# Smooth-quantised layers of a decoder block: first layer by pairs of chunks, last root ahead of tile copies, second layer's copies and roundings spread over other engines

**Profiler page.** The page is one execution under the profiler, slowest core; times in us unless marked ns, Lnnn a source line. Parts: engine busy times, 40 slices in busy tenths (PEclk is TensorE's granted clock), DMA queues, the critical chain, the costliest instruction groups (busy, mean ns, idle before and its releaser), DMA issues.

```text
span 163.0 us, 3447 instructions; the slowest of 8 cores (160.7 to 163.2 us)
## 1 busy us (share of the span) xinstructions
PE 146.7 (90%) x1257; PEld 102.8 (63%) x1259; DVE 120.3 (74%) x250; ACT 102.2 (63%) x210; POOL 78.5 (48%) x113
## 2 busy tenths in 40 slices
PE   7979999999999999999987989989679999999900
PEld 2438787688878877777754655556337677767400
DVE  0054677759688699899867888897679598979782
ACT  4063488162235337645388897799789989886541
POOL 1000699980953076351802981633527585853600
PEclk9999999999999999999999999999999999999995
DMA  4999897000003122300000990000000000000003
GB/s 97 223 310 300 288 367 309 5 4 0 0 8 84 48 50 92 122 0 4 0 0 6 284 394 35 0 6 0 0 0 4 0 0 0 6 0 0 0 0 129
DMA packets 3094, 12.92 MB, mean 79 GB/s; under 512 B 731, under 2 KB 775, under 8 KB 2183
## 3 DMA queue, kind: packets, MB, share of 16 engines
q1 hardware_dynamic: 3079, 12.72, 24.4%
HBM read 12.17 MB, written 0.55 MB: 78 GB/s over the span
## 4 chain that ended last, share of the span: by engine, by line
PE 69%; DVE 9%; ACT 7%; DMA 6%; POOL 4%; issue 2%; SPq 0%; DVEq 0%; POOLq 0%
PE ps L1377 17%; PE ps L1708 12%; DMA raw<-in_wq 6%; PE ps L1695 5%; PE ps L1510 5%; PE ps L1595 3%; PE ps L1576 3%; PE ps L1449 3%; POOL w L770 3%; PE ps L1520 2%; PE ps L1390 2%; ACT gu L478 2%; PE ps L1488 2%; PE ps L1427 2%; PE ps L1620 2%
## 5 line engine op out<-in xcount | busy, mean ns | idle before, releaser
L713 POOL TENSOR_TENSOR rot<-qkv,tab 128x128 f32<-128x128 f32 x32 | 16.9, 558 | 26.4 <-ACT qkv L472 26.4
L656 ACT ACTIVATE ps<-ps,ratio_cols 128x256 f32<-128x256 f32 x49 | 19.2, 452 | 2.5 <-PE ps L1708 1.9
L1708 PE MATMUL ps<-x2T_hi,gu 128*128 128x256 f16 x88 | 20.4, 275 | 0.2 <-ACT x2T_hi L647 0.2
L1708 PE MATMUL ps<-x2T_lo,gu 128*128 128x256 f16 x88 | 20.2, 273 | 0.0
L478 ACT ACTIVATE gu<-ps 128x512 f16<-128x512 f32 x22 | 12.3, 596 | 6.9 <-PE ps L1390 6.9
L1377 PE MATMUL ps<-wqkv_hi,xT_hi 128*128 128x512 f32 x40 | 16.5, 413 | 0.0
L1377 PE MATMUL ps<-wqkv_lo,xT_hi 128*128 128x512 f32 x40 | 15.9, 397 | 0.0
L1377 PE MATMUL ps<-wqkv_hi,xT_lo 128*128 128x512 f32 x40 | 14.7, 391 | 0.0
L1595 PE MATMUL ps<-ident 128*128 128x512 f16 x57 | 14.4, 379 | 0.0
L819 POOL TENSOR_SCALAR h_hi<-h 128x256 fp32r<-128x256 f32 x11 | 9.8, 887 | 9.5 <-DVE h L1265 9.5
L472 ACT ACTIVATE qkv<-ps 128x512 f32<-128x512 f32 x12 | 7.2, 597 | 11.3 <-PE ps L1377 10.9
(11 more groups left out here) (212 smaller groups left out, 371.7 us busy)
## 6 DMA issues: line engine op xcount, KB each, us to landing
ratio_rows<-down_ratios SPq DMA_DIRECT2D x2, 1024.0 KB, 8.3
xb<-in_x SPq DMA_DIRECT2D x2, 512.0 KB, 13.3
raw<-in_wq SPq DMA_DIRECT2D x1, 1024.0 KB, 9.5
raw<-in_wk SPq DMA_DIRECT2D x1, 1024.0 KB, 13.2
raw<-in_wv SPq DMA_DIRECT2D x1, 1024.0 KB, 15.6
wo_raw<-in_wo SPq DMA_DIRECT2D x1, 1024.0 KB, 17.7
mask<-in_masks SPq DMA_DIRECT2D x1, 1024.0 KB, 19.6
w<-in_w SPq DMA_DIRECT2D x2, 512.0 KB, 3.6
```

The costliest lines, as they stand in the source:

```text
L656: nc.scalar.activation(part, part, ACT.Copy, scale=ratio(k * GU_TILES + it + (NI if kind == "up" else 0)))\
L713: nc.gpsimd.tensor_tensor(rot[:, i], x, f, ALU.mult).then_inc(s["rot_a"], 1)
L1708: step = nc.tensor.matmul(bank(kind, it, k)[:, 0:OWN], m["gu"][:, it if kind == "gate" else NI + it, k * P:(k + 1) * P], part[:, k, :], st ...
```

**Timings so far.**

| What | Value |
|---|---|
| median of 3 runs (lowest, highest) | 165.32 us (165.25, 165.33) |
| profiled execution: own time, span of slowest core | 165.08 us, 163.2 us |
| granted clock of the cores in it | 0.982 to 0.992 |
| busy share of the span: PE, DVE, ACT, POOL | 90%, 74%, 63%, 48% |
| chain that ended last, share by engine | PE 69%; DVE 9%; ACT 7%; DMA 6%; POOL 4% |
| last projection of the attention ends (PE L1520) | 80.6 us from the span's start |
| five tile copies of ScalarE behind it (L478) | 80.87 to 83.64 us |
| first of the FFN's matmuls (L1708) | 122.33 us |

**Task.**

```python
x = layernorm(x + attn(x))            # q, k, v projections, rotary, decayed linear attention in chunks of 128, RMS norm, @ Wo
x = layernorm(x + quantised(x, w, v)) # below
x = layernorm(x + ffn(x))             # 4-bit weights: gate, up, silu * up, down (1408 wide), RMS norm

def _smooth_quant_linear(x, w):
    s = jnp.sqrt(jnp.maximum(amax_x, EPS) / jnp.maximum(amax_w, EPS))   # amax over tokens / outputs, by feature
    s = jnp.maximum(s, EPS)
    xs = x / s
    ws = w * s
    x_scale = jnp.maximum(jnp.max(jnp.abs(xs), axis=-1, keepdims=True), EPS) / QMAX
    w_scale = jnp.maximum(jnp.max(jnp.abs(ws), axis=-1, keepdims=True), EPS) / QMAX
    x_q = jnp.clip(jnp.round(xs / x_scale), -QMAX, QMAX)
    w_q = jnp.clip(jnp.round(ws / w_scale), -QMAX, QMAX)
    return x_q @ w_q.T * x_scale * w_scale.T

def _expert_forward(xe, guw, dw):     # xe 512x512, guw 512x512, dw 512x256
    h = _smooth_quant_linear(xe, guw)
    gate, up = jnp.split(h, 2, axis=-1)
    a = jax.nn.silu(gate) * up
    return _smooth_quant_linear(a, dw)
```

**Modification.** The first layer's eight chunks are taken as four pairs in the order w01, x01, w23, x23: one maximum and one inverse by pair, the scales one column at a time. VectorE multiplies w 0 and w 1 in one operation that reads a second copy of the row from PSUM (`w_row_too`); GpSimd has x 0, x 1, w 2, w 3, x 2. ScalarE rounds four chunks, GpSimd three, VectorE one. The first matmul group is split in two by output chunks. The last chunk's root is issued behind two tile copies where it was behind five, its normalisation is cut in halves, and the smoothing root stands ahead of two copies where it stood behind them. In the second layer GpSimd rounds the first half of v, VectorE copies out `aq` and `v_scale`, ScalarE `vq0` and `vq1`; `own_joined(0)` comes before the smoothing columns, two tiles move to a new place "late", and the number of matmuls in several `keep_clock` calls changes.

```diff
--- before.py
+++ after.py
...
-QUANTISED = [("w", c) for c in range(NC)] + [("x", c) for c in range(NC)]
-FOR_FIRST = NC + 1
+QUANTISED = [("w", 0), ("w", 1), ("x", 0), ("x", 1), ("w", 2), ("w", 3), ("x", 2), ("x", 3)]
 TURNED_EARLY = (0, NC - 2)
 BY_GROUP = (0, NC - 1)
-ON_VECTOR = (6, 7)
-ON_POOL = 5
+ON_SCALAR = (0, 1, 2, 3)
+ON_VECTOR = (6,)
+ON_POOL = (5, 4, 7)
 for _n, (_of, _c) in enumerate(QUANTISED):
     BANK_OF[f"{_of}q{_c}"] = 2 + _n % 4
...
@@ -113,17 +113,17 @@
 BESIDE = {}
 for _place, _count in (
         [((1, 1), 2), ((1, 2), 1), ((1, 4), 1), ((2, 1), 2), ((NC - 1, 1), 2), ((NC - 1, "group1"), 1),
-         ((NC - 1, 3), 5)]
-        + [(("expert", 0), 2), (("expert", 1), 2), (("expert", 2), 1), (("expert", 3), 1), (("expert", 4), 2), (("expert", 5), 5),
-           (("expert", 6), 5), (("expert", 7), 1)]):
+         ((NC - 1, 3), 2), ((NC - 1, 4), 1)]
+        + [(("expert", 0), 1), (("expert", 1), 2), (("expert", 2), 1), (("expert", "silu"), 1), (("expert", 3), 1), (("expert", 4), 2),
+           (("expert", 5), 5), (("expert", "late"), 2), (("expert", 6), 5), (("expert", 7), 1)]):
     BESIDE[_place] = [_tiles.pop(0) for _ in range(_count)]
 assert not _tiles
 BESIDE[NC - 1, "group0"] = [("x_max", 0)]
 BESIDE[NC - 1, 2] = [("w_max", 0), ("v_max", 0)]
-BESIDE[NC - 1, 3].insert(2, ("x_max", 1))
-BESIDE["expert", 0].append(("v_max", 1))
-
-MAX_BANKS = {("w_max", 0): 1, ("v_max", 0): 2, ("v_max", 1): 3, ("x_max", 0): 4, ("x_max", 1): 4, ("x_max", 2): 1}
+BESIDE[NC - 1, 3].append(("x_max", 1))
+BESIDE[NC - 1, 4].insert(0, ("v_max", 1))
+
+MAX_BANKS = {("w_max", 0): 1, ("v_max", 0): 2, ("v_max", 1): 3, ("x_max", 0): 4, ("x_max", 1): 4, ("x_max", 2): 1, ("x_max", 3): 2}
...
@@ -534,6 +537,8 @@
         if n + 1 < NC and n not in TURNED_EARLY:
             turned_out(n + 1)
         beside(n, 3)
+        if n == NC - 1:
+            x1_root(n)
         beside(n, 4)
...
@@ -558,7 +563,6 @@
     projected(1, 1)
     for n in range(NC):
         chunk(n)
-    x1_root(NC - 1)
     beside("expert", 0)
...
@@ -590,30 +594,29 @@
     wait_full(act, "ratio_rows", 0)
     nc.scalar.activation(m["ratios_turned"][:, :], bank("ratio_rows", 0)[0:DN_COLS, 0:P], ACT.Copy)\
         .then_inc(drain("ratio_rows", 0), 1)
+    smooth_root(0)
     beside("expert", 1)
-    smooth_root(0)
-    beside("expert", 2)
     wait_full(act, "w_row", 0)
     nc.scalar.activation(m["w_row"][:, :], bank("w_row", 0)[:, :], ACT.Copy).then_inc(drain("w_row", 0), 1)
     wait_full(act, "x_row", 0)
     nc.scalar.activation(m["x_row"][:, :], bank("x_row", 0)[:, :], ACT.Copy).then_inc(s["x_row_copied"], 1)
     load_table(ACT.Silu)
-    for at in range(3):
-        round_chunk(at)
+    beside("expert", 2)
+    round_chunk(0)
+    round_chunk(1)
     chunk_out(0)
+    round_chunk(2)
     round_chunk(3)
-    round_chunk(4)
     chunk_out(1)
     chunk_out(2)
     chunk_out(3)
+    chunk_out(5)
     chunk_out(4)
-    wait_full(act, "w_scale", 0)
-    nc.scalar.activation(m["w_scale_row"][:, :], bank("w_scale", 0)[:, :], ACT.Copy).then_inc(drain("w_scale", 0), 1)
-    chunk_out(5)
     chunk_out(6)
+    chunk_out(7)
     for c in range(NC):
-        if c == 1:
-            chunk_out(7)
+        if c == NC - 1:
+            beside("expert", "silu")
         wait_drained(act, f"gu{c}", 0)
         nc.scalar.activation(act_s[:, c, 0:HALF], act_s[:, c, 0:HALF], ACT.Silu).then_inc(s["h_silu_done"], 1)
     load_table(ACT.Sqrt)
@@ -626,13 +629,9 @@
     act.wait_ge(s["a_row_inv_done"], 1)
     for c in range(NO):
         to_integers(m["a_own"][:, c, :], m["a_rows"][:, 2, c:c + 1]).then_inc(s["a_rounded"], 1)
-    act.wait_ge(s["a_row_inv_done"], 2)
-    for c in range(NC // 2):
-        to_integers(m["v"][:, c, :], m["a_rows"][:, 2, NO + c:NO + c + 1]).then_inc(s["a_rounded"], 1)
-    integers_out("aq", m["q1T"][:, 0, :].rearrange("p (k t) -> p k t", k=KH))
     integers_out("vq0", m["q2T"][:, 0:KH, 0:HALF])
-    wait_full(act, "v_scale", 0)
-    nc.scalar.activation(m["scale_row"][:, :], bank("v_scale", 0)[:, :], ACT.Copy).then_inc(drain("v_scale", 0), 1)
+    integers_out("vq1", m["q2T"][:, 0:KH, HALF:E])
+    beside("expert", "late")
     beside("expert", 6)
     for c in range(NO):
...
@@ -766,16 +765,21 @@
     second_half_joined(0)
     wait_drained(pool, "w_row", 0)
-    for c in range(1, NC):
+    def x_scaled(c):
+        nc.gpsimd.tensor_tensor(m["act_s"][:, c, :], m["xb"][:, c, :], m["x_row"][:, :], ALU.mult).then_inc(s["x_scaled"], 1)
+
+    pool.wait_ge(s["x_row_copied"], 1)
+    x_scaled(0)
+    x_scaled(1)
+    for c in range(2, NC):
         nc.gpsimd.tensor_tensor(m["w"][:, c, :], m["w"][:, c, :], m["w_row"][:, :], ALU.mult).then_inc(s["w_scaled"], 1)
-
-    pool.wait_ge(s["x_row_copied"], 1)
-    for c in range(NC - 1):
-        nc.gpsimd.tensor_tensor(m["act_s"][:, c, :], m["xb"][:, c, :], m["x_row"][:, :], ALU.mult).then_inc(s["x_scaled"], 1)
-
-    pool.wait_ge(s["row_inv_done"], ON_POOL + 1)
-    x = m["act_s"][:, QUANTISED[ON_POOL][1], :]
-    nc.gpsimd.tensor_scalar(x, x, m["rows"][:, 2, ON_POOL:ON_POOL + 1], ROUND, ALU.mult, ALU.add).then_inc(s["pool_rounded"], 1)
+    x_scaled(2)
+
+    for at in ON_POOL:
+        pool.wait_ge(s["row_inv_done"], at // 2 + 1)
+        of, c = QUANTISED[at]
+        x = m["w" if of == "w" else "act_s"][:, c, :]
+        nc.gpsimd.tensor_scalar(x, x, m["rows"][:, 2, at:at + 1], ROUND, ALU.mult, ALU.add).then_inc(s["pool_rounded"], 1)
     for c in range(NC - 1):
         pool.wait_ge(s["h_silu_done"], c + 1)
@@ -790,6 +794,11 @@
     nc.gpsimd.tensor_tensor(m["v"][:, NC // 2:, :], m["v"][:, NC // 2:, :],
                             m["v_row"][:, :].unsqueeze(1).broadcast_to([P, NC // 2, HALF]), ALU.mult)\
         .then_inc(s["v_scaled"], 1)
+
+    pool.wait_ge(s["a_row_inv_done"], 2)
+    for c in range(NC // 2):
+        nc.gpsimd.tensor_scalar(m["v"][:, c, :], m["v"][:, c, :], m["a_rows"][:, 2, NO + c:NO + c + 1], ROUND, ALU.mult, ALU.add)\
+            .then_inc(s["early_v_rounded"], 1)
     pool.wait_ge(s["late_v_rounded"], NC // 2)
...
@@ -919,8 +928,10 @@
     def normalise_of(n):
         dve.wait_ge(s["x1_root_done"], n + 1)
         then_wait(nc.vector.reciprocal(m["ln"][:, 1, n:n + 1], m["ln"][:, 0, n:n + 1]))
-        nc.vector.tensor_scalar(m["xb"][:, n, :], m["xb"][:, n, :], m["mv"][:, n, 0:1], m["ln"][:, 1, n:n + 1],
-                                ALU.subtract, ALU.mult).then_inc(s["x1_done"], 1)
+        parts = ((0, HALF, "x1_first_half_done"), (HALF, E, "x1_done")) if n == NC - 1 else ((0, E, "x1_done"),)
+        for lo, hi, done in parts:
+            nc.vector.tensor_scalar(m["xb"][:, n, lo:hi], m["xb"][:, n, lo:hi], m["mv"][:, n, 0:1], m["ln"][:, 1, n:n + 1],
+                                    ALU.subtract, ALU.mult).then_inc(s[done], 1)
     def feature_max(kind, c):
...
@@ -929,6 +940,14 @@
             m["v_colmax"][:, c].rearrange("p c k -> p (c k)")
         nc.vector.tensor_reduce(dst, bank(kind, c)[:, :].rearrange("p (k t) -> p k t", t=P), AX.X, ALU.max,
                                 apply_absolute_value=True).then_inc(drain(kind, c), 1)
+
+    def last_half_max(half):
+
+        use = "x_max", NC - 2 + half
+        wait_full(dve, *use)
+        ks = slice(half * KH, (half + 1) * KH)
+        nc.vector.tensor_reduce(m["x_colmax"][:, 2, ks], bank(*use)[:, 0:HALF].rearrange("p (k t) -> p k t", t=P), AX.X, ALU.max,
+                                apply_absolute_value=True).then_inc(drain(*use), 1)
     def queries_decayed(n):
...
@@ -1022,7 +1041,6 @@
     attention_lo(NC - 1)
     normalise_of(NC - 2)
     feature_max("v_max", 0)
-    residual_of(NC - 1)
     act_s, xb, w, v, own = m["act_s"], m["xb"], m["w"], m["v"], m["own"]
...
@@ -1083,24 +1101,25 @@
         of, c = QUANTISED[at]
         return (w if of == "w" else act_s)[:, c, :]
-    def chunk_max(at):
-        of, c = QUANTISED[at]
-        if of == "w":
-            dve.wait_ge(*((s["w0_scaled"], 1) if c == 0 else (s["w_scaled"], c)))
-        else:
-            dve.wait_ge(*((s["last_x_scaled"], 1) if c == NC - 1 else (s["x_scaled"], c + 1)))
-        row_max(source(at), m["rows"], slice(at, at + 1)).then_inc(s["max_done"], 1)
-
-    def chunk_scale(n):
-        dve.wait_ge(s["max_done"], n + 1)
-        row_scales(m["rows"], slice(n, n + 1)).then_inc(s["scale_done"], 1)
-
-    def chunk_inverse(n):
-        dve.wait_ge(s["scale_done"], n + 1)
-        inverse_scales(m["rows"], slice(n, n + 1)).then_inc(s["row_inv_done"], 1)
+    def pair_max(pair):
+
+        dve.wait_ge(*((s["w01_scaled"], 1), (s["x_scaled"], 2), (s["w_scaled"], 2), (s["x_scaled"], 3))[pair])
+        if pair == 3:
+            dve.wait_ge(s["last_x_scaled"], 1)
+        of, c = QUANTISED[2 * pair]
+        row_max((w if of == "w" else act_s)[:, c:c + 2, :], m["rows"], slice(2 * pair, 2 * pair + 2)).then_inc(s["max_done"], 1)
+
+    def pair_scale(pair):
+        dve.wait_ge(s["max_done"], pair + 1)
```

(196 more changed lines are left out.)

**Forecast.** No engine is full for long between attention's last projection and the FFN's first matmul; a chain of small steps through four engines bounds it. 1.1 + 0.4 + 0.8 = 2.3 us, 165.3 to 163.0 us, range 161.5 to 164.7.

**Outcome.** The kernel needs nearly the same time, 0.41% less.

| | before | changed |
|---|---|---|
| median time | 165.62 us | 164.83 us |
| ratio to before (95% interval) | 1 | 0.9959 (0.9939 to 0.9979) |
| profiled execution: own time, span of slowest core | 165.08, 163.2 us | 164.93, 163.0 us |

The change makes the kernel 0.4% faster, about 0.7 us, where 2.3 us were forecast; 164.8 lies just above the forecast's range, which ended at 164.7. In some executions of either kernel the cores of a whole die run at a lower clock; the medians of this table include them, the ratios leave them out.

The account below looks back on a forecast made before the run.

Parts of the forecast that it names:

- The root: Last variance to root start, ahead of the first layer: with two tile copies ahead, it starts once the variance is there, 1.1 us less.
- The first layer: GpSimd's first product to end of last rounding, 11.4 us: products 1.4 us less, waits give some back, 0.4 us counted.
- The second layer: Joining of a to scaling of the result, 8.4 us: first join hidden and ScalarE's queue divided, together 0.8 us less.
- the first join: Second layer: VectorE's first join, 0.44 us, goes into the wait for the root.
- Dividing ScalarE's queue: Second layer: roundings and copies before the last matmuls divided among three engines, another 0.4 us less.
- The falling clock: First layer's 16 matmuls: TensorE gaps drop the clock to 1.2 GHz, 4 us more, time 167 us; slower had 0.13.
- 1.41 us for each product of w: First layer, GpSimd: two products of w at 1.41 and three at 1.24 us, five taking 6.5 us instead of 7.96.

**Why the prediction was wrong in size.**

The forecast was 2.3 us less; 0.7 us (0.4%, interval 0.2 to 0.6%) were measured. Its direction and its account of the root held; its sums for the two layers did not. The direction was the root's doing: the first layer moved the other way than forecast.

**The root, forecast 1.1 us.** It said that the root stood 1.1 us behind the variance because of tile copies. Held: the root started 1.11 us earlier (0.21 us from the start of the variance instead of 1.32). Two terms that the forecast left out came on top: the smoothing root ahead of its two copies brought 0.18 us, and the way from the root to the maxima, with the normalisation cut in halves, 0.09 us. So the smoothing columns came 1.38 us earlier. The kernel before with this part alone, the arithmetic of both layers left as it was, kept 1.37 of it to the end of the first layer and took 0.9936 of the time before (0.9896 to 0.9976).

**The first layer, forecast 0.4 us less.** This is the step that failed, and the main cause of the small gain. Counted behind the columns the layer became 0.77 us longer (21.10 - 3.56 = 17.54 us against 21.71 - 4.94 = 16.77). The forecast counted GpSimd's products and the roundings and took the end of the last rounding for the end of the layer. From GpSimd's first product to that point it gained even more than forecast, 9.42 us against 11.43. But from there to the last scaling of the hidden rows, a term that the forecast put at nothing, 5.80 us passed where 3.96 were before.

Most of the loss is one small operation. The change put a floor of two numbers (the lower bound of the second layer's weight maxima) between the scales and the inverse of the second pair, while GpSimd multiplied w: it took 1.06 us, until the product ended, instead of the 0.16 us of the kernel before, where GpSimd was idle at that moment, and x 0, x 1, TensorE's first matmul group and with them w 3, w 2, all copies and the last matmuls came later in turn. With that floor and the reciprocal behind it moved to where GpSimd's work is over, and nothing else, the layer ended 0.84 us earlier and the kernel took 0.9924 of the time before (0.9890 to 0.9958). With the floor left in place but done one column at a time, the layer ended 0.72 us earlier. These gains are shown by the stage, on all eight cores, and not by the time: the first interval overlaps the changed kernel's (0.9939 to 0.9979), and the second kernel took 0.9957 of the time before.

Free of the stall the pairs are worth 0.08 us against single chunks behind the same columns (20.26 against 20.34 us from the variance), not 0.4. The last rounding ends 1.2 us earlier than with single chunks (15.20 against 16.39), but 5.06 us still pass from there to the last scaling. GpSimd now begins with x and so waits for the second row (first product 5.88 us from the variance, 4.95 with the old order), and TensorE takes w 3 and w 2 behind its first matmul group, in its fixed order. Moving TensorE's transposes of w 3 and w 2 ahead of the first matmul group also brought 0.66 us with the stall in place, so that order is a second cause; whether its gain adds to that of the moved floor was not run.

The Trainium skill, "SBUF — State Buffer", section "Who interferes with whom", says that a VectorE tensor_scalar in a two-port mode and a GpSimd instruction exclude each other, and that whichever starts second is blocked until the other ends. The trace agrees: 1.06 us beside the product, ending within 0.02 us of it, 0.16 us alone. The Trainium skill, "VectorE: DVE Perf Modes", section "Mode 2×_2P — use both read ports for one tensor", has this mode split the access pattern in half along its outermost dimension longer than one, for a single source in SBUF. This agrees with two columns waiting (1.06 us) and one column taking 0.15 us.

**The second layer, forecast 0.8 us less.** From the last scaling of hidden rows to the scaling of the result the changed kernel took 11.08 us at the full clock where 11.49 were before: 0.41 us, half of the forecast. The term that failed is the first join (0.44 us), which was to vanish in the wait for the root: up to the late roundings of v only 0.06 us were gained, as the product behind the joins then waited 0.23 us for its row from TensorE. Dividing ScalarE's queue, forecast at 0.4 us, gave the other 0.35 us, behind those roundings. On cores whose TensorE clock fell to 1.2 GHz the stretch took 12.4 and 12.5 us, 0.9 to 1.0 more than before.

**The falling clock, named as the way to the other side, for the first layer and 4 us.** It came, in another place and at another price: in the second layer, where ten idle matmuls ahead of the last transposes were removed, it fell on two of eight cores of the profiled execution and cost 1.3 and 1.4 us on them. Since the slowest core is the time, executions in which a core's mean clock was below 0.979, as on the fallen ones, had a median of 164.93 us (11 of them) and those with none 164.41 us (7). With five idle matmuls put back, the fall all but vanished (1 of 82 cores instead of 21 of 156), but they delayed every core by 0.28 us, and the time was 0.9986 of before (0.9948 to 1.0024), so they are not shown to pay.

Put together, at the full clock: 1.38 - 0.77 + 0.41 = 1.02 us. The spans behind the variance say the same (1.0 us), and the executions without a fallen core lie 1.1 us below the kernel before (164.41 against 165.53 us). The 0.7 us measured are 0.3 less than the sum; the half microsecond between executions with a fallen core and without one is of the size to explain that, but the share was not measured by itself. Of the 1.6 us between forecast and measurement the first layer is 1.17 us, 0.84 of it the stalled floor.

**What to carry to other kernels.**

Where VectorE and GpSimd work side by side, look at the tiny operations too: here a two-number tensor_scalar lasted until the GpSimd product beside it ended, and its place in VectorE's fixed order decided who waited behind it. Give it one column at a time or a place where GpSimd rests. Count a stage to the step that the next stage needs, not to the last of its big operations. And when idle matmuls are cut, look at the granted clock of all cores, since the slowest one of eight is the time.

**What was not expected of the hardware.**

- A VectorE tensor_scalar on 128x2 in SBUF took 1.06 us beside a GpSimd product and 0.16 us without one; on 128x1 it took 0.15 us beside the same product. The changed kernel has the same once more, ahead of the variance, in the first layer's floor on 128x4 (core 0, timeline of POOL and DVE); where the kernel before has this floor, with GpSimd idle, it took 0.14 us:

```profile
78.96 1.04 POOL L760 TENSOR_TENSOR x_parts<-xb,own 128x512 f32<-128x512 f32 x1 [0.36 <-DVE xb L933]
79.41 0.62 DVE L1062 TENSOR_SCALAR smooth<-w_colmax 128x4 f32<-128x4 f32 x1
```

- It works the other way too, in the kernel before: VectorE's product of w 0 started at 88.49, and GpSimd's three products of w from 88.53 took 4.24 us, one of them 1.77 us and another 1.27 us, where two without such a neighbour took 2.50 (1.25 each): about 0.5 us of waiting. The forecast's 1.41 us for each product of w had this wait in it; the five products took 6.19 us instead of 6.5.
- The granted clock fell from 2.4 to 1.2 GHz on some cores and not on others that had done the same work to 0.01 us, after 4 us in which TensorE was busy 1.55 and 1.41 of 2 us and no gap was longer than 0.51 us. What picks the core stays open.
